# Second stage of a graph and expert network on one core: groups of two node tiles instead of four, steps of two experts, inverse roots on VectorE

**Profile.** How to read it: one execution, slowest core, us unless ns; L and a number is a source line. 1 busy time by engine, 2 the same in 40 slices (tenths; PEclk the granted TensorE clock), 3 DMA queues, 4 the chain that set the end, 5 groups by cost and what they waited for, 6 DMA issues and landing times. The chain is left out here.

```text
span 2931.7 us, 54480 instructions
## 1 busy us (share of the span) xinstructions
PE 2590.8 (88%) x19092; PEld 2412.7 (82%) x19092; DVE 2166.2 (74%) x5110; ACT 1560.4 (53%) x3295; POOL 1937.2 (66%) x1696
## 2 busy tenths in 40 slices
PE   5799935799999999999999994589999999999999
PEld 5799825788888888888888873489999999999999
DVE  8898836578788787878778755677777777777773
ACT  3477636689888888988888762111212121212112
POOL 0355548778777877787787302777777777777770
PEclk9999965799999999999999997699999999999999
DMA  2133345332332333233233204788888888888880
GB/s 75 6 77 83 83 128 155 90 104 86 114 109 87 110 110 110 82 117 109 87 108 109 63 22 128 211 203 212 208 210 215 215 205 213 214 213 205 215 210 23
DMA packets 241962, 390.31 MB, mean 133 GB/s; under 512 B 43642, under 2 KB 115218, under 8 KB 241426
## 3 DMA queue, kind: packets, MB, share of 16 engines
q0 software_dynamic: 163072, 310.24, 41.6%
q1 hardware_dynamic: 78324, 74.90, 8.0%
q10 hardware_dynamic: 288, 1.61, 0.2%
HBM read 343.43 MB, written 43.19 MB: 132 GB/s over the span
## 5 line engine op out<-in xcount | busy, mean ns | idle before, releaser
L1408 POOL DMA_INDIRECT f_got<-h_tab,list_cols x784 | 960.9, 1226 | 272.9 <-issue 214.1
L2120 POOL DMA_INDIRECT n_got<-h_tab,edge_cols x784 | 808.3, 1031 | 238.5 <-issue 229.6
L1689 DVE TENSOR_TENSOR f_hlo<-edge_cols,f_hhi 128x1024 fp32r<-128x1024 f32 (+1 forms) x208 | 241.9, 1163 | 277.7 <-ACT f_hhi L1497 277.7
L1584 PE MATMUL bank<-f_mhi,f_hot 128*128 128x256 f32 x1168 | 317.6, 304 | 116.2 <-DVE f_mlo L1683 116.0
L2184 ACT ACTIVATE n_hrh<-bank 128x512 fp32r<-128x512 f32 x196 | 117.0, 597 | 535.5 <-PE bank L2253 535.5
L1492 ACT ACTIVATE edge_cols<-bank,f_shf,f_scl 128x512 f32<-128x512 f32 (+1 forms) x416 | 297.0, 746 | 158.3 <-PE bank L1399 125.8
L1467 ACT ACTIVATE f_got<-f_got,list_cols 128x256 f32<-128x256 f32 x784 | 332.6, 496 | 66.9 <-DMA f_got<-h_tab,list_cols 66.7
L1584 PEld LDWEIGHTS bank<-f_mhi,f_hot 128*128 128x128 f32 x1168 | 238.4, 204 | 133.4 <-issue 129.2
L2231 PE MATMUL bank<-n_got,n_hot_h 128*128 128x256 f32 x784 | 243.0, 310 | 105.7 <-DMA n_got<-h_tab,edge_cols 62.7
L1585 PE MATMUL bank<-f_mlo,f_hot 128*128 128x256 f32 x1168 | 309.1, 297 | 0.0
L400 POOL DMA_INDIRECT list<-runs,off_i x98 | 156.4, 1596 | 221.2 <-DVE off_i L759 99.9
(11 more groups left out here) (329 smaller groups left out, 7835.4 us busy)
## 6 DMA issues: line engine op xcount, KB each, us to landing
f_got<-h_tab,list_cols POOLq DMA_INDIRECT x784
n_got<-h_tab,edge_cols POOLq DMA_INDIRECT x784
n_rows<-acc_tab SPq DMA_DIRECT2D x24, 256.0 KB
out_rows<-n_rows SPq DMA_DIRECT2D x24, 256.0 KB
h_tab<-acc SPq DMA_DIRECT2D x37, 128.0 KB
edge_cols<-in_w SPq DMA_DIRECT2D x16, 256.0 KB, 3.4
acc<-in_x SPq DMA_DIRECT2D x4, 896.0 KB
h_tab<-hbuf SPq DMA_DIRECT2D x7, 512.0 KB
```

What stands on the lines that cost most here:

```text
L1408: nc.gpsimd.indirect_dma_start(got[:, s % RING0, u, :], None, h_tab[0], bass.IndirectOffsetOnAxis(gidx0[:, s * U + u:s * U + u + 1], 0), b ...
L1584: nc.tensor.matmul(tile_bank(t), lhs, mhi[:, s % 2, u, :], start=begins, stop=False)
L1689: nc.vector.tensor_tensor(hlo[l][:, :, 0:w], rl[:, :, 0:w], hhi[l][:, :, 0:w].bitcast(F32), ALU.subtract).then_inc(s_lo[l], 1)
L2120: nc.gpsimd.indirect_dma_start(got[:, s % RING, u, :], None, h_tab[1], bass.IndirectOffsetOnAxis(gidx[:, s * U + u:s * U + u + 1], 0), bou ...
```

**Old kernel.**

| Part | From the profile |
|---|---|
| time of the profiled execution; its span | 2933.63 us; 2931.7 us |
| whole span, busy | PE 2590.8 us (88%), DVE 2166.2 (74%), ACT 1560.4 (53%), POOL 1937.2 (66%) |
| last gather of this stage; last matmul | within 1630-1650 us; within 1770-1790 us |
| 800-1600 us: slots done (500 gathers, 4 in a slot) | 125 |
| 800-1600 us: ACT relu 128x512 from PSUM; ACT scaling 128x256 | 770 ns each; 496 ns each |
| 800-1600 us: ACT table loads at the Sqrt and the Exp | 15 of 1283 ns |
| DVE 128x1024 fp32r, one; DVE 128x512 fp32r, one | 1.22 us; 0.68 us |
| DVE small operations of a group (softmax sums), one | 0.18 to 0.19 us |

**Task.**

```
x = x + (segment_sum(edge_val * (LN(x) @ Wl)[src], dst) + bl + LN(x) @ Wr + br)
z = LN(x)
h = relu(bn1(z @ W1[e] + b1[e]))          # for each of 8 experts, 256 x 256
h = relu(bn2(h @ W2[e] + b2[e]))
x = x + sum_e softmax(mean_axis0(z[None]) @ Wr + br)[:, e] * (h @ Wo[e] + bo[e])
# the mean is over an axis of length one: each node has gates of its own
```

**Change tried.** A group has two tiles, and a step takes two experts: the two halves of each 512-column bank, of `rl`, `hhi` and `hlo` belong to two experts over the same 256 columns of the group. The first group, one tile, takes four experts in a step. So a step has as many columns as before, layers 0 and 1 have 256-column matmuls instead of 512-column ones, and relu has one instruction per expert. `rl` has one buffer per layer. The square roots and their table loads leave ScalarE: VectorE makes an inverse root by a shift, a seed and three Newton steps (11 dependent instructions instead of 5). The long VectorE operations are done in two halves. The output layer of the step before stands ahead of the edges of its slot. Rows of six groups can be loaded, instead of three of twice the size. By the formulas of the program, the experts' steps lie so:

| | before | after |
|---|---|---|
| steps in all | 104, 8 of them of one tile | 98, all of full width |
| group 0 | slots 10 to 25 | slots 10 to 13 |
| further steps start with slot | 26 | 18 |
| last step ends with slot | 217 | 209 |

```diff
-GS = 4
+GS = 2
+ROW_SETS = 6
+SEED = float(0x5f3759df)
+ROOT_STEPS = 11
...
+            rl = (rl0, sb3("rl1", [P, F, W4]))
...
+            def experts_of(g):
+                return W4 // (width(g) * P)
+
+            CUM = tuple(itertools.accumulate((EXPERTS0 // experts_of(g) for g in range(NG)), initial=0))
+            STEPS = CUM[NG]
...
-                FFN.append(max(READY[g] + 5, FFN[-1] + 2 * EXPERTS0 if g else 0))
+                FFN.append(max(READY[g] + 5, FFN[-1] + 2 * (CUM[g] - CUM[g - 1]) if g else 0))
...
                 def relus(l, n):
...
-                    if l:
-                        act.wait_ge(s_lo[0], n + 1)
-                    elif n:
-                        act.wait_ge(s_lo[1], n)
+                    if n:
+                        act.wait_ge(s_lo[l], n)
...
-                        nc.scalar.activation(rl[:, m, 0:w], bank[(i + m) % 3][:, 0:w], ACT.Relu,
-                                             bias=shf[:, l, e, m:m + 1], scale=scl[:, l, e, m:m + 1]).then_inc(s_relu, 1)
+                        for j, e in enumerate(experts):
+                            last = nc.scalar.activation(rl[l][:, m, columns(g, j)], bank[(i + m) % 3][:, columns(g, j)],
+                                                        ACT.Relu, bias=shf[:, l, e, m:m + 1], scale=scl[:, l, e, m:m + 1])
+                        last.then_inc(s_relu, 1)
...
-                        nc.scalar.activation(scale[:, t:t + w], var[:, t:t + w], ACT.Sqrt).then_inc(s_sd, 1)
...
                 def layer(l, n):
...
-                        for f in range(F):
-                            last = three(bank[i % 3][:, 0:w],
-                                         whi[l][:, e, f, m * P:(m + 1) * P], wlo[l][:, e, f, m * P:(m + 1) * P],
-                                         hi_x[:, f, 0:w], lo_x[:, f, 0:w], f == 0, f == F - 1)
+                        for j, e in enumerate(experts):
+                            if g == 0 and m == 0:
+                                pe.wait_ge(s_wlo, 3 * e + l + 1)
+                            at = columns(g, j if l else 0)
+                            hi_x, lo_x = (hhi[0], hlo[0]) if l else (xhi, xlo)
+                            for f in range(F):
+                                last = three(bank[i % 3][:, columns(g, j)],
+                                             whi[l][:, e, f, m * P:(m + 1) * P], wlo[l][:, e, f, m * P:(m + 1) * P],
+                                             hi_x[:, f, at], lo_x[:, f, at], f == 0, f == F - 1)
...
                     if s in AT[0]:
                         layer(0, AT[0][s])
+                    if s in AT[3]:
+                        outputs(AT[3][s])
                     if s < EGROUPS:
                         edges(s)
-                    if s in AT[3]:
-                        outputs(AT[3][s])
                     if s in AT[1]:
                         layer(1, AT[1][s])
...
                 def lower_messages(s):
                     dve.wait_ge(s_mhi, s + 1)
-                    nc.vector.tensor_tensor(mlo[:, s % 2, :, :], got[:, s % RING0, :, :],
-                                            mhi[:, s % 2, :, :].bitcast(F32), ALU.subtract).then_inc(s_mlo, 1)
+                    for part_of in (slice(0, U // 2), slice(U // 2, U)):
+                        last = nc.vector.tensor_tensor(mlo[:, s % 2, part_of, :], got[:, s % RING0, part_of, :],
+                                                       mhi[:, s % 2, part_of, :].bitcast(F32), ALU.subtract)
+                    last.then_inc(s_mlo, 1)
...
+                def inverse_root(r, v, x, counter, base):
+
+                    bits, seed = v.bitcast(I32), r.bitcast(I32)
+                    nc.vector.tensor_scalar(x.bitcast(I32), bits, 1, None, ALU.arith_shift_right).then_inc(counter, 1)
+                    dve.wait_ge(counter, base + 1)
+                    nc.vector.tensor_scalar(seed, x.bitcast(I32), -1.0, SEED, ALU.mult, ALU.add).then_inc(counter, 1)
+                    for i in range(3):
+                        dve.wait_ge(counter, base + 3 * i + 2)
+                        nc.vector.tensor_tensor(x, r, r, ALU.mult).then_inc(counter, 1)
+                        dve.wait_ge(counter, base + 3 * i + 3)
+                        nc.vector.scalar_tensor_tensor(x, x, -0.5, v, ALU.mult, ALU.mult).then_inc(counter, 1)
+                        dve.wait_ge(counter, base + 3 * i + 4)
+                        nc.vector.scalar_tensor_tensor(r, x, 1.5, r, ALU.add, ALU.mult).then_inc(counter, 1)
+                    dve.wait_ge(counter, base + ROOT_STEPS)
```

More of the change, by code:

```diff
@@ L1282, in build @@
             nwt = sb3("nwt", [P, NTILES])
-            xraw, rl = (edge_cols[:, b * F * W4:(b + 1) * F * W4].rearrange("p (f n) -> p f n", f=F) for b in range(2))
+            xraw, rl0 = (edge_cols[:, b * F * W4:(b + 1) * F * W4].rearrange("p (f n) -> p f n", f=F) for b in range(2))
+            rl = (rl0, sb3("rl1", [P, F, W4]))
             iota_i = xraw[:, 0, 0:2 * P].bitcast(I32)
             braw = xraw[0:EXPERTS0, 1, 0:D]
-            xhi = sb3("xhi", [P, F, W4], F32R)
-            xlo = sb3("xlo", [P, F, W4], F32R)
+            xhi = sb3("xhi", [P, F, GS * P], F32R)
+            xlo = sb3("xlo", [P, F, GS * P], F32R)
             glog = sb3("glog", [P, GS, EXPERTS0])
@@ L1318, in build, with step_experts, columns @@
             READY = [edges_end(tile(g, width(g) - 1)) for g in range(NG)]
+            def experts_of(g):
+                return W4 // (width(g) * P)
+            CUM = tuple(itertools.accumulate((EXPERTS0 // experts_of(g) for g in range(NG)), initial=0))
+            STEPS = CUM[NG]
+            GROUP_OF_STEP = [g for g in range(NG) for _ in range(CUM[g], CUM[g + 1])]
             FFN = []
             for g in range(NG):
-                FFN.append(max(READY[g] + 5, FFN[-1] + 2 * EXPERTS0 if g else 0))
-            STEPS = NG * EXPERTS0
+                FFN.append(max(READY[g] + 5, FFN[-1] + 2 * (CUM[g] - CUM[g - 1]) if g else 0))
             def begin(n):
-                return FFN[n // EXPERTS0] + n % EXPERTS0 * 2
+                g = GROUP_OF_STEP[n]
+                return FFN[g] + (n - CUM[g]) * 2
+            def step_experts(n):
+                g = GROUP_OF_STEP[n]
+                per = experts_of(g)
+                return g, range((n - CUM[g]) * per, (n - CUM[g]) * per + per)
+            def columns(g, i):
+                return slice(i * width(g) * P, (i + 1) * width(g) * P)
             AT = [{begin(n) + d: n for n in range(STEPS)} for d in range(5)]
-            DONE = [FFN[g] + 2 * EXPERTS0 + 2 for g in range(NG)]
-            NORM4 = [DONE[g] + (1 if g == NG - 1 else 2) for g in range(NG)]
+            DONE = [FFN[g] + 2 * (CUM[g + 1] - CUM[g]) + 2 for g in range(NG)]
+            NORM4 = [DONE[g] + (1 if g == NG - 1 else 3) for g in range(NG)]
             BASE = [DONE[g] + (1 if g == NG - 1 else 6) for g in range(NG)]
+            BIAS = [READY[g] + (10 if g == NG - 2 else 9) for g in range(NG)]
             UPPER = [n + 1 for n in NORM4]
@@ L1333, in build @@
             SLOTS = DONE[-1] + 6
-            OUTS = [sum(width(m // EXPERTS0) for m in range(n)) for n in range(STEPS + 1)]
+            OUT_TILES = W4 // P
             USES = []
             for g in range(NG):
[L1340 to L1343, removed]
+                USES.append((READY[g] + 2, "turn", g, 0))
+                USES.append((BIAS[g], "bias", g, 0))
                 USES.append((READY[g] + 4, "logit", g, 0))
@@ L1350, in build @@
             SLOTS = max(SLOTS, USES[-1][0] + 2)
-            assert all(NORM4[h] > READY[g] + 4 or LOWER[h] < READY[g] + 1 for g in range(NG) for h in range(NG))
             def pair_width(g, j):
@@ L1371, in row, with before4, behind @@
             def row(g, k):
-                return store[g % 3][:, k, :]
+                return group_rows(g)[:, k, :]
             def group_rows(g, a=0, b=None):
-                return store[g % 3][:, a:width(g) if b is None else b, :]
+                at = g % 2 * GS
+                return store[g // 2 % 3][:, at + a:at + (width(g) if b is None else b), :]
             def before(k):
-                return (acc[:, 4, :], acc[:, 5, :], acc[:, 6, :], part[:, 6, :])[k]
-            def behind(j, w=2):
-                return (part, xn)[j][:, 4:4 + w, :]
+                return acc[:, 4 + k, :]
+            def before4(k):
+                return (acc[:, 6, :], part[:, 6, :])[k]
+            def behind(k):
+                return part[:, 4 + k, :]
             def tile_rows(table, g, a=0, b=None):
@@ L1438, in _ @@
                     piece(i)
-                load(2)
+                for g in range(2, ROW_SETS):
+                    load(g)
                 for g in range(NG):
@@ L1446, in _ @@
                     wait_apart(sp, s_lower, g + 1)
[L1447 to L1455, removed]
+                    sp.dma_start(tile_rows(h_tab[1][:, 0:D], g), part[:, 4:4 + width(g), :]).then_inc(s_hst, 16)
+                    for k in range(width(g)):
```

(87 more changed lines are left out.)

76 lines of the change are left out of this document (20 added, 56 removed).

**Forecast.** The prediction took TensorE to bound the stage where edges and experts run together, busy 376.70 of 400 us. Its terms, -40 + 6 - 3 + 17 - 45 + 20 = -45 us, gave 2888 us, range 2845 to 2922 us.

**After the run.** New time over old: 0.9949, so faster.

The changed kernel takes 2915.64 us (median; 2912.3 to 2917.35) against 2930.33 us for the kernel before on the same chips. The ratio is 0.9949, with a 95% interval of 0.9938 to 0.9959: 15 us faster, a third of what was forecast.

The account below looks back on a forecast made before the run.

Parts of the forecast that it names:

- The tail: Stage's end without edges: experts end at slot 209 instead of 217, four steps of about 10 us leave it, 40 us less.
- the last group's smaller normalisation and stores: After the last experts: the last group's normalisation and stores, half as large, give perhaps 3 us.
- The head: First slots with edges: four expert steps move there, eight slots go from 5.7 to 6.4 us each, some 6 us more.
- 256 columns instead of 512: TensorE, steps with edges: narrower matmuls add about 0.2 us a step, 17 us over 85 steps.
- Output layer ahead of the edges: Steps with edges: low messages get nearly 3 us more, taking most of their waits, some 45 us less over the stage.
- VectorE: the step that failed: Steps with edges: VectorE's work grows from 10.3 to 11.9 us of a 12.8 us step, giving back 20 us.
- strongest rival: Steps with edges: VectorE's root chains delay low messages and hidden layers, 13.5 us a step, about 2956 us; slower, chance 0.09.
- the lost table loads: ScalarE: 15 table loads of 1.28 us go, which helps it; no separate term in the sum.

**Why the forecast had the right side and three times the size.**

I forecast 45 us less, to 2888 us; the change brought 15 us, to 2915.64.

**The main cause.** The inverse roots on VectorE took back most of the gain. With the square roots alone put back on ScalarE and everything else as changed, the kernel takes 2879.85 us, 50 us under the kernel before; the move of the roots costs 36 us. A root is 11 dependent operations on 128x2 elements, 0.16 to 0.34 us each and 2.1 to 2.4 us together, and groups of half the size need it twice as often. It runs while ScalarE's high half of a hidden layer lies ready: in one group that half was ready at 992.5 us, VectorE began its low half at 996.61, and TensorE stood for 2.42 us. With one Newton step instead of three the wait at that place shrank to under 0.3 us and the kernel took 2878.31 us.

The waits cost twice. After a wait of over 2 us TensorE's granted clock often falls from 2.4 to 1.2 GHz for a stretch in which 256-column matmuls follow each other after 0.21 us instead of 0.12, about 1.5 us each time. Behind the first 40 slots the changed kernel has 8 such stretches, the kernels with one Newton step or with the square roots on ScalarE none. So about 12 of the 36 us come through the clock (an estimate, 8 times 1.5 us), which my forecast did not have in it.

**The tail: right.** I said that steps ending eight slots earlier take four steps of 10 us out of the tail without edges, 40 us. The tail from the last edge matmul to the last expert matmul fell from 124.7 to 83.4 us, 41 us. For the last group's smaller normalisation and stores I had 3 us; from the last expert matmul to the next stage's first gather it is 3.0 us less. Another 5.8 us between the two profiles lie ahead of this stage and behind it, where nothing was changed.

**The head: about right.** I said that the earlier experts slow the first slots by 6 us. The first 40 slots took 8.8 us longer.

**256 columns instead of 512: right.** I said 17 us for TensorE's closer and more numerous matmuls. Counted by the median distance between starts, a slot has 0.11 us more of TensorE's work, 18 us over the 155 slots behind the head.

**Output layer ahead of the edges: about right, but not as a thing by itself.** I said that most of the waits for low messages go, 45 us. With the edges put first again, the changed kernel takes 2969.95 us, so the order is worth 54 us in it. In the kernel before, the same exchange alone is worth 10 us (2920.35 us): there 45.3 us of waits for low messages in 800 us are replaced by 37.8 us of waits for low halves and relus. In that kernel GpSimd's gathers come one behind the other, with 13.1 us in 800 not spent on them or on issuing them, and ScalarE waits 53.4 us for their rows. So the gathers stand in the way of more; that is read from the trace, and no run takes it away alone. What an order of instructions is worth depends on what limits the kernel next.

**VectorE: the step that failed.** I estimated its added work rightly in kind, 0.9 us a step for roots, 0.4 for halves, 0.3 for small operations, and saw it busy 11.9 us of 12.8. (It was busy 356.74 us of 400, so 11.6 of the 13.0 us that a step took.) Then I let it give back only 20 us, half of what the order wins, with no more ground than that 11.9 of 12.8 us is not full. The roots alone cost 36 us and the halves 14 us, each measured by taking it out of the changed kernel; the two need not add up, but together they are far more than 20. For closer matmuls, the order and VectorE I had 17 - 45 + 20 = -8 us; the 155 slots behind the head took 21.4 us longer. What TensorE loses per slot to waits and to the slower clock, which I had about halved, stayed: 0.54 us before, 0.56 after. The forecast did name the mechanism, as its strongest rival: root chains that delay the hidden layers in every group, a step of 13.5 us, 2956 us, slower at a chance of 0.09. It is what happened, only weaker: a step took 13.0 us. The error was to price VectorE's work by its share of busy time. It works in order between ScalarE's high half and TensorE's product, so what stands ahead of the low half delays TensorE: 2.4 us of root work taken out of eight slots shortened them by 1.7 us in the mean (52.2 to 50.5 us), 1.1 us directly (51.6 to 50.5, slots without a fall of the clock) and the rest through the clock.

**Another place did not help, and it isn't ScalarE.** With the second root two slots later, away from the first, the kernel took more, not less: 2930.63 us, with a wait of 2.6 to 2.7 us in the new place. With the roots on ScalarE that engine is busy 390.06 us of 400, 41 us of 800 in table loads, and TensorE waits for it only 5.7 us in 800. I had counted the lost table loads as help; they helped an engine that was hardly waited for. Shown is that root work taken out of both places helps and that this one move doesn't; why the later place is worse by 15 us stays open, and no other place was tried.

**The halves.** The change cuts VectorE's long operations (one-hot matrix, low messages, low halves) in two. Whole, they start 1.14 us apart, in halves 1.20 us; 24 of them in eight slots are 1.4 us, and with whole ones the eight slots take 51.1 us instead of 51.6, or of 53.1 with a fall of the clock, of which one is left instead of 8; the kernel takes 2899.92 us. Most of what the halves cost, about 10 of 14 us, is thus the clock's. "VectorE: DVE Perf Modes" in the Trainium skill (section "The TRN2 errata — SBUF-src ops pay a fixed extra latency per instruction") says that a fixed cost per instruction is paid once by a large tile and per piece by many small ones; the trace agrees in direction, with 0.06 us a cut between starts.

**What to carry to other kernels.**

Where an engine works in order between two others, price added work by what stands behind it in the queue at the moment of the longest wait, not by the engine's busy share: in these kernels VectorE at 88 to 89% busy was the bottleneck, and ScalarE at 97.5% was none. Look also at what a wait of TensorE does to the clock behind it. Before moving small dependent operations off an engine that spends time on table loads, look at whether anyone waits for it, and count how often they run once groups are halved. Test a bundle by taking its parts out again one at a time; here three parts (the roots, the halves, the order) measured +36, +14 and -54 us inside a result of -15.

**What the runs showed of the hardware.**

Three things that I had not expected. First, GpSimd's gathers take longer beside long VectorE operations with two SBUF inputs: in the changed kernel, with whole operations of 1.22 us a gather takes 1267 ns in the mean, with halves of 0.68 us 1147 ns, while the shortest gather stays near 1007 ns in both. "SBUF — State Buffer" in the Trainium skill (section "SBUF: two separate sides") says that VectorE and GpSimd take an exclusive lock on a shared port pair, for a whole instruction, and that a two-input VectorE operation counts against a GpSimd operation that reads SBUF; the difference of 120 ns fits that, and no run here isolates the lock.

Second, ScalarE held 97.5% of busy time (390.06 of 400 us) with two table loads of 1.28 us in every group, in a kernel that is 36 us faster than the one in which it is 90% busy.

Third, how often TensorE's granted clock fell to 1.2 GHz went with its long waits. Behind the first 40 slots with edges, in one profile of each kernel:

| kernel | TensorE's longest wait | waits of 2 us or more | stretches at 1.2 GHz |
|---|---|---|---|
| before | 2.3 us | 17 | 10 |
| changed | 2.4 us | 20 | 8 |
| changed, one Newton step | 1.3 us | 0 | 0 |
| changed, square roots on ScalarE | 1.3 us | 0 | 0 |
| changed, operations whole | 2.4 us, mostly 2.1 | 20 | 1 |
| changed, edges ahead of the output layer | 2.5 us | 20 | 19 |
| changed, second root two slots later | 2.7 us | 20 | 9 |
| before, output layer ahead of the edges | 1.9 us | 0 | 5 |

Not each long wait is followed by one, and the last row has five with shorter waits.
